# Adaptive-norm transformer block with attention and routed experts: the block table worked out on all partitions and a batch earlier, one register load a block, twelve row buffers, pads between loads, and the second norm's row carried in the queue rows

### Which function is being tuned?

```python
x = x + ga * attn(layernorm(x) * (1 + ca) + sa)
h = layernorm(x) * (1 + cb) + sb                  # the kernel's h2
normed = h * rsqrt(mean(h * h) + 1e-6) * norm_weight
w, e = top_2(softmax(normed @ router.T)); w = w / w.sum()
moe = sum over k of w[k] * down[e[k]] @ (silu(gate) * up)   # gate, up = gate_up[e[k]] @ normed
out = x + gb * (h + clip(alpha, -0.5, 2) * moe)
```

### Which lines change?

It has these parts:

- `gated` and `output_base` are gone from POOL, and with them the tile `gbh`. POOL works out `root3`, the reciprocal of the third root (`third_root`), and from the two weights two columns of the queue row (`shares_of`): weight times alpha, and weight times `root3`. The queue row is one element longer. In the block stage DVE multiplies the row by the second column (`taken`) and adds that in `weighted`, so that a block's result already holds its share of `h2`. The modulation rows in `bc` lose one of four 128-wide parts, and one DVE operation on them goes.
- `load_bc` waits for `h2_ready` where it waited for `gbh_ready`; the last one is issued behind the first three block loads.
- The table has one partition a block, on narrow tiles. The first 37 blocks' table is done within the iteration in which q is 11; the other one between steps 12 and 17 where it was between 15 and 21.
- PE, ACT and SP load one register for each block.
- `XBUF` is 12. The pads alternate with the loads of blocks 22 to 29. The broadcast of `gba` is issued behind block 36's load.
- `odds` of batches 14 and 15, an exponential on ACT, becomes a power on POOL (`ebase` holds e), at steps 7 and 13. Sends, weights and rows of the last batches sit at other steps.
- `across(0)` and `taken(0)` move from the last iteration's middle to behind it.

The core of the diff:

```diff
...
-        XBUF = 8
+        XBUF = 12
         DEEP = 3
-        UNR2 = XBUF
...
+        ge = sb("ge", [P, E])
+        gw = sb("gw", [P, NE1])
+        bf_ = sb("bf_", [P, 4])
+        bi = sb("bi", [P, 2, 2], i32)
...
-        REGS, LOADED = 8, 4
+        REGS = 4
+
+        def listed(b, kind):
+
+            j, part = (b, 0) if b < FIRST else (b - FIRST, 1)
+            return bi[j:j + 1, part, kind:kind + 1]
...
-                eng.reg_load([experts[(b + c) % REGS] for c in range(n)], bi[0:1, 0, b:b + n])
+                eng.reg_load([experts[b % REGS]], listed(b, 0))
...
-                need(sp, s["gbh_ready"], a - 1)
-                src = modrow[col(a), 0:4 * D].to_broadcast([P, 4 * D])
+                need(sp, s["h2_ready"], a - 1)
+                src = modrow[col(a), 0:3 * D].to_broadcast([P, 3 * D])
...
+            def load(b):
                 _, rows = nc.values_load_multi_w_load_instructions(
-                    bi[0:1, 1, first:first + count], engines=[mybir.EngineType.SP], min_val=0, max_val=DUMMY * P)
-                ready()
-                for n, row in enumerate(rows):
-                    b = first + n
-                    need(sp, yscat[slot(b)], uses(b) * DMA)
-                    sp.dma_start(xb[:, slot(b), :], queue[bass.ds(row, P), :]).then_inc(xb_in[slot(b)], DMA)
+                    listed(b, 1), engines=[mybir.EngineType.SP], min_val=0, max_val=DUMMY * P)
+                need(sp, yscat[slot(b)], uses(b) * DMA)
+                sp.dma_start(xb[:, slot(b), :], queue[bass.ds(rows[0], P), :]).then_inc(xb_in[slot(b)], DMA)
+
+            def pad(e):
+
+                _, rows = nc.values_load_multi_w_load_instructions(
+                    padi[0:1, e:e + 1], engines=[mybir.EngineType.SP], min_val=0, max_val=DUMMY * P - P)
+                sp.dma_start(queue[bass.ds(rows[0], P), :], cst[:, C_PAD:C_PAD + PAYW]).then_inc(s["padded"], DMA)
...
-            load(0, XBUF, queues_begun)
+            queues_begun()
+            for b in range(3):
+                load(b)
+            load_bc(B - 1)
+            for b in range(3, 22):
+                load(b)
+            sp.wait_ge(s["pad_ready"], 1)
+            for e in range(E):
+                load(22 + e)
+                pad(e)
+            for b in range(22 + E, FIRST):
+                load(b)
             sp.wait_ge(s["sc_done"], NQ * B)
-            gb_rows = modrow[:, 4 * D:5 * D].rearrange("(o b) d -> o b d", o=1)
+            gb_rows = modrow[:, 3 * D:4 * D].rearrange("(o b) d -> o b d", o=1)
             sp.dma_start(gba[:, :, :], gb_rows.to_broadcast([P, B, D])).then_inc(s["gba_in"], DMA)
-            load(8, XBUF)
-            load(16, XBUF)
-
-            sp.wait_ge(s["pad_ready"], 1)
-            _, rows = nc.values_load_multi_w_load_instructions(
-                padi[0:1, :], engines=[mybir.EngineType.SP], min_val=0, max_val=DUMMY * P - P)
-            for row in rows:
-                sp.dma_start(queue[bass.ds(row, P), :], cst[:, C_PAD:C_PAD + PAYW]).then_inc(s["padded"], DMA)
-            load(24, XBUF)
-            load(32, FIRST - 32)
             sp.wait_ge(s["table_ready"], 2)
-            load(FIRST, 3, queues_written)
-            for b in range(FIRST + 3, NBLK, XBUF):
-                load(b, min(XBUF, NBLK - b))
...
-                if n % LOADED == LOADED - 1:
-                    load_experts(n + 2)
+                load_expert(n + 2)
...
-                if n == 13:
-                    odds(14)
-                    odds(15)
...
+                need(dve, yscat[slot(b)], uses(b) * DMA)
+                ts(ysb[:, slot(b), :], xb[:, slot(b), 0:D], xb[:, slot(b), D + 2:D + 3], None, ALU.mult)\
+                    .then_inc(s["own_ready"], 1)
...
-                need(dve, yscat[slot(b)], uses(b) * DMA)
-                ts(ysb[:, slot(b), :], YP[:, 0:D], xb[:, slot(b), D:D + 1], None, ALU.mult).then_inc(s["y_ready"], 1)
+                need(dve, s["own_ready"], b + 1)
+                stt(out=ysb[:, slot(b), :], in0=YP[:, 0:D], scalar=xb[:, slot(b), D:D + 1],
+                    in1=ysb[:, slot(b), :], op0=ALU.mult, op1=ALU.add).then_inc(s["y_ready"], 1)
...
+                need(pool, s["rstd3_ready"], u + 1)
+                need(pool, s["cols_ready"], u - 1)
+                G.tensor_tensor(root3[:, par(u), :], ve3[:, :], rstd3[:, :], ALU.mult)\
+                    .then_inc(s["root3_ready"], 1)
...
+            def shares_of(q):
+
+                need(pool, s["w_ready"], q + 1)
+                need(pool, s["root3_ready"], q + 1)
+                G.tensor_tensor(pl[:, par(q), :, :, D], wts[:, :, :],
+                                alpha[:, :].rearrange("p (t k) -> p t k", t=1).to_broadcast([P, T, 2]), ALU.mult)
+                own = root3[:, par(q), :].rearrange("p (t k) -> p t k", k=1).to_broadcast([P, T, 2])
+                G.tensor_tensor(pl[:, par(q), :, :, D + 2], wts[:, :, :], own, ALU.mult)\
+                    .then_inc(s["cols_ready"], 1)
...
-                    output_base(q)
                     result_rows(q)
                 if norm:
-                    gated(u)
...
+            def odds(q):
+
+                need(pool, s["dif_ready"], q + 1)
+                G.tensor_tensor(ex[:, par(q), :], ebase[:, :], dif[:, par(q), :], ALU.pow).then_inc(s["ex_ready"], 1)
...
-                if n == 0:
-                    output_base(13)
-                if n == 1:
-                    gated(14)
-                if 3 <= n <= 4:
+                if 3 <= n <= 6:
                     send(13, n - 3)
-                if 6 <= n <= 7:
-                    send(13, n - 4)
+                if n == 7:
+                    odds(14)
                 if n == 8:
                     result_rows(14)
-                    output_base(14)
-                if n == 10:
-                    gated(15)
-                if n == 12:
+                if 9 <= n <= 12:
+                    send(14, n - 9)
+                if n == 13:
+                    odds(15)
+                if n == 14:
                     result_rows(15)
-                if 14 <= n <= 17:
-                    send(14, n - 14)
-                if 18 <= n <= 21:
-                    send(15, n - 18)
-                if n == 22:
-                    output_base(15)
+                if 15 <= n <= 18:
+                    send(15, n - 15)
...
```

More of the change, by code:

```diff
@@ L79 @@
 C_BLK = C_IDS + 4 * B
-C_PAD = C_BLK + NBLK
+C_PAD = C_BLK + 1
 CW = C_PAD + PAYW
@@ L163, in adaln_kernel @@
         h2 = sb("h2", [P, T, D])
-        gbh = sb("gbh", [P, T, D])
         h2Ts = sb("h2Ts", [P, S])
@@ L371, in emit @@
                     keys_out(f)
-                if attn:
+                if attn and a < B - 1:
                     load_bc(a)
@@ L867, in _ @@
                 last_batches(n)
-                if n % LOADED == LOADED - 2 and n > 0:
-                    load_experts(n + 3)
+                load_expert(n + 3)
         @block.vector
@@ L978, in modulate @@
                 need(dve, s["pl_ready"], u)
-                need(dve, s["gbh_ready"], u)
                 for t in range(T):
@@ L1057, in weights @@
             def weights(q):
-                need(dve, s["pl_ready"], q + 1)
+                need(dve, s["cols_ready"], q)
                 need(dve, s["den_ready"], q + 1)
-                V.reciprocal(pl[:, par(q), :, 0, D], den[:, :]).then_inc(s["c0_ready"], 1)
+                V.reciprocal(wts[:, :, 0], den[:, :]).then_inc(s["c0_ready"], 1)
                 need(dve, s["pd_ready"], q + 1)
@@ L1139, in left_rows @@
             def left_rows():
[L1141 to L1144 removed]
+                chain(ts(bf_[:, 1:2], bf_[:, 1:2], done[:, 0:1], J, ALU.add, ALU.add))
+                chain(ts(bf_[:, 2:3], bf_[:, 1:2], -1.0, float(DUMMY), ALU.mult, ALU.add))
             def left_table():
[L1148 to L1151 removed]
+                chain(stt(out=bf_[:, 3:4], in0=bf_[:, 2:3], scalar=ge[:, NE1:E], in1=bf_[:, 1:2],
+                          op0=ALU.mult, op1=ALU.add))
+                cp(bi[:, 1, 0:1], bf_[:, 0:1])
+                ts(bi[:, 1, 1:2], bf_[:, 3:4], float(P), None, ALU.mult).then_inc(s["table_ready"], 1)
             def taken(b):
@@ L1199, in emit @@
                     clip(a, 1)
+                if q == EARLY - 1:
+                    block_rows()
+                if attn:
                     clip(a, 2)
                 if q == EARLY - 1:
-                    first_counts()
-                if a == B - 1:
-                    taken(0)
+                    first_table()
                 if norm:
@@ L1249, in last_batches @@
                 if n == 8:
+                    shares(14)
+                    weights(14)
+                if n == 9:
                     first_done()
@@ L1260, in last_batches @@
                     margins(15)
+                    left_counts()
                 if n == 13:
-                    shares(14)
-                    weights(14)
-                if n == 14:
                     need(dve, s["dest_ready"], 15)
```

(31 more changed lines are left out.)

111 lines of the change are left out of this document (50 added, 61 removed).

### What does the profiler show before the change?

One profiled execution on the slowest core, in us unless ns is written; L12 is line 12 of the kernel. 1 busy time (PEld: TensorE's weight loads), 2 busy tenths in 40 slices (PEclk: granted clock), 3 DMA queues, 4 the chain that ended last, 5 costly groups with the idle time before them and its releaser, 6 DMA issues.

```text
span 454.0 us, 11788 instructions
## 1 busy us (share of the span) xinstructions
PE 365.8 (81%) x3935; PEld 300.1 (66%) x3935; DVE 312.9 (69%) x948; ACT 268.6 (59%) x468; POOL 258.4 (57%) x306
## 2 busy tenths in 40 slices
PE   3728889988999999998779998939999999999100
PEld 1415667765766766665447997939999999998000
DVE  2506899999899999999967765624544444444194
ACT  2326789986888888886556668423555555554000
POOL 3010255878789898888763684654444444444264
PEclk9967999997999999999868999887999999999755
DMA  8355666656666666666865122231222122121494
GB/s 274 82 135 142 163 161 158 157 148 169 155 169 179 163 180 180 174 164 168 291 241 141 48 70 60 61 94 43 60 65 66 53 55 58 51 55 43 118 299 138
DMA packets 56027, 59.37 MB, mean 131 GB/s; under 512 B 7167, under 2 KB 48128, under 8 KB 55712
## 3 DMA queue, kind: packets, MB, share of 16 engines
q1 hardware_dynamic: 51648, 50.15, 42.4%
q0 software_dynamic: 4320, 8.47, 5.6%
HBM read 34.81 MB, written 24.23 MB: 130 GB/s over the span
## 4 chain that ended last, share of the span: by engine, by line
PE 35%; POOL 20%; SPq 14%; DMA 12%; issue 10%; DVE 5%; ACT 1%; POOLq 0%; ACTq 0%; DVEq 0%
PE SC L643 19%; POOL queue L1398 10%; PE OB L655 9%; DMA qdram<-rope 4%; POOL rstd L1390 3%; POOL gbh L1379 3%; SPq L352 3%; SPq L332 2%; SPq L362 2%; DVE pt L1313 2%; SPq L386 2%; DMA ydram<-ysb,xb 2%; PE FA L557 2%; SPq L347 2%; DMA stq<-qdram 2%
## 5 line engine op out<-in xcount | busy, mean ns | idle before, releaser
L1435 POOL DMA_INDIRECT ydram<-ysb,xb x71 | 69.4, 977 | 84.2 <-DVE ysb L1223 74.2
L643 PE MATMUL SC<-xTs,wgu 128*128 128x128 f32 x852 | 110.6, 281 | 4.6 <-issue 3.6
L643 PEld LDWEIGHTS SC<-xTs,wgu 128*128 128x128 f32 x852 | 103.1, 196 | 7.4 <-issue 5.8
L711 ACT ACTIVATE pt<-SC 128x1536 f32<-128x1536 f32 x64 | 92.6, 1447 | 25.9 <-PE SC L471 25.8
L944 DVE SCALAR_TENSOR_TENSOR pt<-pt,cst 128x1024 f32<-128x1024 f32 x64 | 81.2, 1268 | 13.6 <-ACT pt L711 13.5
L1398 POOL DMA_INDIRECT queue<-pl,dest x64 | 74.3, 1161 | 15.4 <-issue 14.8
L471 PE MATMUL SC<-stq,stk 24*128 24x256 f32 (+1 forms) x1024 | 64.1, 367 | 15.9 <-DMA stq<-qdram 12.0
L780 ACT ACTIVATE sg<-SC 128x384 f32<-128x384 f32 x71 | 34.8, 490 | 70.0 <-PE SC L643 69.4
L1157 DVE COPY xTs<-FA 128x128 f32<-128x128 f32 x71 | 20.7, 291 | 73.1 <-PE FA L557 64.6
L471 PEld LDWEIGHTS SC<-stq,stk 24*128 24x128 f32 x1024 | 49.3, 197 | 31.3 <-DMA stq<-qdram 13.5
L772 ACT ACTIVATE wgu<-gu,ws 128x704 f32 x71 | 62.1, 875 | 12.2 <-issue 12.1
(11 more groups left out here) (156 smaller groups left out, 524.4 us busy)
## 6 DMA issues: line engine op xcount, KB each, us to landing
stk<-kdram SPq DMA_DIRECT2D x64, 96.0 KB
stq<-qdram SPq DMA_DIRECT2D x64, 96.0 KB
xb<-queue SPq DMA_DIRECT2D x71, 65.0 KB, 1.8
kdram<-rope SPq DMA_DIRECT2D x32, 128.0 KB
qdram<-rope SPq DMA_DIRECT2D x32, 128.0 KB
bc<-modrow SPq DMA_DIRECT2D x16, 256.0 KB
pt<-ydram SPq DMA_DIRECT2D x16, 256.0 KB, 5.2
gu<-gup SPq DMA_DIRECT2D x1, 2816.0 KB
```

The costliest lines, as they stand in the source:

```text
L643: last = mm(GUB[b % 2][:, n, c * P:(c + 1) * P], wgu[:, b % 2, n, c * P:(c + 1) * P], xTs[:, b % DEEP, :], start=True, stop=True)
L711: af(pt[:, j, :, 0:S + P], SC[:, :, 0:S + P], ACT.Exp, scale=SCALE).then_inc(s["exp_done"], 1)
L1435: G.indirect_dma_start(ydram, bass.IndirectOffsetOnAxis(xb[:, slot(b), D + 1:D + 2].bitcast(u32), 0), ysb[:, slot(b), :], None, bounds_che ...
```

### What were the times without the change?

| | |
|---|---|
| median of 3 runs | 459.27 us (453.78 to 459.58) |
| profiled execution | 455.82 us |
| its span in the trace | 454.0 us |
| mean granted clock of PE | 0.916 of full speed |
| busy share of the span: PE, DVE, ACT, POOL | 81%, 69%, 59%, 57% |

### Did it help?

The kernel now needs 3.5% less time.

The changed kernel takes 440.88 us (median of 4 runs, 438.67 to 443.83) against 458.29: ratio 0.9648, 95% interval 0.9601 to 0.9695, faster by 3.5%. The forecast was 431, range 418 to 446. Medians and ranges are over all runs; the ratios leave out a run that is over 1.5% above the fastest of its kernel.

A forecast was written before the change was run, and what follows sets the result against it. Batch stage: three chains (DVE's work, POOL's order, SP's queue) share 12.54 us; block stage: 2.12 us steps plus disturbances. Terms sum to -23.1 from a 454.0 span, plus 1.8 around it, small waits -1.5: 431 us, range 418 to 446.

The forecast's parts named there:

- Batch stage: Eight steady batches: POOL sheds net 1.6 each, but what DVE gets back decides, 0.35 a batch: -2.8 us.
- handover: Between batch and block stage: no wait for `gbh`, shorter register loads, table finished sooner: -3 us.
- Register loads: PE's block steps: 16 four-register loads cost 0.50 each; single loads of about 0.3 are hidden: -8 us.
- Pads: Around block 24: alternating pads with loads, plus twelve buffers, removes PE's whole stall: -9 us.
- Table switch: ACT in the block stage: odds as POOL powers avoid bringing in another table and switching back for SiLU: -3.8 us.
- POOL's queue: First block steps: two sends and scatters a step put POOL behind, delaying DVE's odds near steps 8 and 14: +3.5 us.
- Own share on DVE: Block stage: 71 added multiplications of 128x128 behind `taken` fit DVE's free time: 0 us.
- the stall stays: Rival at the pads: pad and load pairs need over 2.12 us a step, the stall only moves: 440 us, 5%.
- the first steps clog: Rival in the first block steps: POOL's backlog at its upper bound, own multiplications cost too: about 438 us, 11%.
- POOL's relief in full: Rival in the batch stage: POOL's own order sets the 12.54 period, most of 12.8 us won: 421 us, 12%.
- A floor per load: Rival in the block steps: each single load takes 0.53, about 0.1 sticks out of every step: 438 us, 7%.
- slower: Rival in the block steps: one register costs PE what four do, 0.50 in every step: 466 us, 4%.

The follow-up runs named there:

- experiment 1: Changed kernel with three `bc` buffers, SP issuing `bc` in the wait for the queries' landing instead of before their store: 438.78 us, ratio 0.9598.
- 9: Changed kernel with three `bc` buffers and `bc` issued from ACT's queue instead of SP's, except the last: 440.35 us, ratio 0.954.
- 8: Changed kernel with `bc` four parts wide again, the fourth not read: 446.19 us, ratio 0.9721.
- Experiment 3: Changed kernel with POOL's old two multiplications and addition put back, with their waits, on tiles nothing reads: 448.6 us, ratio 0.9821.
- Experiment 10: Changed kernel, ACT waiting for `gu` alone and PE for `dn`, POOL's powers one step sooner, ahead of the scatter: 436.98 us, ratio 0.9443.
- experiment 11: Changed kernel, PE loading four registers every fourth step, the pads in one piece between the loads of blocks 23 and 24: 445.46 us, ratio 0.9643.
- 2: Kernel before the change with three `bc` buffers and `bc` issued in SP's wait for the queries' landing: 454.6 us, ratio 0.996.
- 7: Kernel before the change with a queue row of 131 elements instead of 130, the extra one unread: 457.89 us, ratio 1.0004.
- experiment 12: Changed kernel with `bc` moved, ACT's wait and POOL's powers repaired, four-register loads from 16-divisible and 4-bytes-on addresses among the last 30 blocks: 440.12 us, ratio 0.9544.

### Why was the prediction right, and where its terms were not?

The sign and the range hold; the point is 10 us too low. Of the signs that it named, the even steps, the short loads, the missing stall and table load, and DVE's waits for the odds came out; the batch period of 12.2 (12.73) and `wgu` without a long wait (6.71) did not. By its terms:

- **Batch stage, -2.8, and handover, -3: together about -2 by the medians, +1.4 in the profile.** The step that failed is that DVE, at 24.72 of 25, decides and gives back what POOL stops holding. DVE did get time back (86 of 100 us busy for 96.5), and so did POOL, but the keys' and queries' way through DRAM did not get faster. The text itself had read the same 12.55 off SP's queue; it had not read that from 40 to 102 us the chain ran through that queue and not through POOL. Experiments 1 and 9 show that neither the place nor the queue of `bc`'s issue sets the period; 8 is a hint that the bytes moved count, no more. Experiment 3 prices POOL's work: with the wide operations still there beside the narrow ones the kernel would be 7.7 us slower than it is. Which part of the transfers sets the pace (their sum, the landing of a store before its load, or single ones of the 16 transfer engines, whose mean share is only 0.62) stays open.
- **Handover.** The table's work and SP's loads did go, and ACT, PE and DVE stood ready sooner; `wgu` then waited 6.71 where it had waited 3.56, for the landing of the weights, 16.89 us behind an issue that was no earlier. The prediction had put that wait down to register loads in part. Experiment 10 shows the other part, the landing of `dn`. In the kernel before `wgu` started 15.98 behind the issue of `dn`, so the same landing may have held it there too; that trace does not show it.
- **Register loads, -8: right in size, wrong in its price.** All steps from block 19 on are bare. But "one register is about 0.3, four 1.0" is no price per register: four cost 0.34 from an address that 16 divides. The kernel before read blocks 5 to 8, 9 to 12 and so on, always 4 bytes behind one that 16 divides; its first load, of blocks 0 to 3, began on such an address, and took 534 ns. By that the same -8 was to be had by shifting the list by one; this was not run.
- **Pads, -9: right in the mechanism, too small.** No idle stands at block 24. The stall that went was worth 10.7, since the step behind it ran at half clock and was long too; the prediction's sentence that no stage is to be won by the clock does not hold there. The twelve buffers, with short loads on SP, are enough to remove the stall; the alternation was not needed (experiment 11). Whether the alternation alone would do with eight buffers was not tried.
- **Table switch, -3.8, and POOL's queue, +3.5: the first right, the second too small.** ACT loads no table between the first step and the last. Of the 3.8, part was the clock (0.63 and 0.52 from 285 to 289 us): in the traces of experiments 2 and 7, with the same switch, the two steps were 2.2 above bare ones. POOL's backlog was the named mechanism at the named places, steps 8 and 14, but DVE waited 6.7 and PE lost 3.90 + 5.93 + 3.02 - 3 x 2.12 = 6.5. What was left out: ahead of the powers in POOL's queue stand the roots of batches 14 and 15 (two ahead of `odds(14)`, one more ahead of `odds(15)`), and a wait of 0.82 ahead of each first send; and the clock fell behind the second wait. In six other kernels with this order of POOL and no more work on it the same three steps lose 5.0 to 7.6; in the three with 5.0 the clock stayed at 1.00 there and the step at block 18 took 2.17.
- **Own share on DVE, 0: right.** 0.28 us each, with 14.75 of 25 us busy.

The block stage's terms sum to -17.3 by the forecast; with the measured pads and backlog they are -8 - 10.7 - 3.8 + 6.5 = -16.0, and -15.9 was measured. The forecast's sum was 431.2 before rounding (454.0 - 23.1 + 1.8 - 1.5). From there to the 440.9 it is: +2.5, since the sum starts from the profiled execution, 455.82, where the median of the kernel before is 458.29; +3.8 for the first stretch by the medians; +3.0 for the backlog; -1.7 for the pads; +1.5 for the dozen small waits, an estimate that these terms leave no room for; +0.5 behind the last block: 440.8. That the pads gave more than forecast was luck. Among the rivals "the stall stays" (440) is nearest by its number alone, for PE does not stand at the pads; "the first steps clog" (438) named what happened, but with a backlog of 10 where 6.5 was measured. "POOL's relief in full" (421) fails by its condition: POOL has idle time now, in batches that are no shorter on the mean. "A floor per load" and "slower" fail by the bare steps. The Trainium skill, page "DMA: Bandwidth & Descriptors", section "Latency and other measured facts", gives a register load a floor of some 600 ns; here 71 single loads took 306 ns in the middle, and the measurement decides.

### What carries over to other kernels?

Where three chains share a period, taking work from two of them buys only the distance to the third: before counting the relief of an engine, follow the chain through the whole stage, and read off whether the transfer queue has any gap. A register load was priced here by its address as well as by its count, so a list that is read in fours should begin its fours where 16 bytes begin. A stall of PE can cost more than its idle time: look at the clock of the steps behind it. When a small result moves to another engine's queue, count everything that stands ahead of it there, and put it ahead of the long instructions if somebody waits.

### What was not expected of the hardware?

- A load of four registers took 0.34 us from an address that 16 divides and 1.03 from one 4 bytes on (experiment 12).
- SP's issue of a 128 KB store took 0.35 us right behind eight loads, and 3.09 for one of the same size behind three more stores and a broadcast, while the mean share of the 16 transfer engines was 0.62 (0.66 in experiment 1). In experiment 1, with the broadcast moved away, the issue of `qdram<-rope` took 4.29 for 2.52.
- An indirect DMA on POOL started 0.82 us behind the POOL operation that wrote its rows.
- With PE idle from 299.2 to 306.96 us the granted clock was 0.50 from 303 to 312, and the step behind the idle time took 4.05 us for 2.12 (kernel before).
